# Attention's division moved beside the attention, and a last stage without transpositions

## What was changed

In attention, after each step, a DMA spreads the four rows of sums over 128 partitions (`dens_out`). After every second step four DMAs move the 16 context rows of each head of the odd slot into the empty half of the blocks of the even slot (`close_up`), DVE takes the reciprocals of both steps' sums (`invert`), a DMA writes them to device memory, and in the next step another reads them back, broadcast over the 16 rows of each head, into the freed odd slot (`inverse_in`). POOL multiplies the closed-up slot by them in two halves (`divide`). So a division follows its attention by up to two steps; the last pair's lies in the expert stage. The rows of `w_o` are reordered on the host to fit the closed-up layout.

In the expert stage DVE adds the bias to the input rows in place, 16 additions, one at every third tile from tile 20.

In the last stage PE projects straight from `ctxT`. All 32 loads of expert rows are issued at once, into the odd slots of `ctxT` and into room left by `w_gu`; the small loads of weights go away, since scales are read from `weight` where it lies. ACT scales the second expert row, DVE adds the projection and then the first row (scaled in the same instruction), POOL adds the second row, and the sum is stored from where it lies.

```diff
--- before.py
+++ after.py
@@ -131,6 +131,8 @@
 SOFTMAX_AT = (1, 5)
 MAP_FROM = 5
 MAP_UNITS = (6, 7, 8, 9)
+INVERT_AT = 8
+DIVIDE_AT = (4, 5)
 
 
 def item_orders():
@@ -589,6 +591,8 @@
     mrest = sb("mrest", [P, 4 * KT])
     msplit = sb("msplit", [P, 3, 4 * KT], BF16)
     mparts = sb("mparts", [12 * KT, 2, P], BF16)
+    dens = sb("dens", [P, 2, S // 32])
+    inverse = sb("inverse", [P, 2, S // 32])
     ident_b = sb("ident_b", [P, P], BF16)
     room, early = keep["w_gu_room"], keep["route"]
     rank_of, tile_no, reset, ones, tri = (early[name] for name in ("rank_of", "tile_no", "reset", "ones", "tri"))
@@ -630,6 +634,8 @@
     exp_ready = sem("exp_ready")
     both_ready = sem("both_ready")
     routed = sem("routed")
+    den_in, inv_set, inv_out, inv_in = sem("den_in"), sem("inv_set"), sem("inv_out"), sem("inv_in")
+    closed, scaled = sem("closed"), sem("scaled")
 
     RING = 2
 
@@ -752,6 +758,43 @@
             act.wait_ge(stored["parts"][q], 16 + 16 * NC)
         act.wait_ge(stored["p3"], 2 + 4 * NC)
 
+    def dens_out(sp, q):
+        sp.wait_ge(ctx_taken, 1 + 2 * (q + 1))
+        if q >= 1:
+            sp.wait_ge(den_in, 16 * q)
+        if q >= 2:
+            sp.wait_ge(inv_set, q // 2)
+        sp.dma_start(dens[:, q % 2, :], keep["ctxT"][HD:P:32, q, :]).then_inc(den_in, 16)
+    def close_up(sp, p):
+        for h in range(4):
+            sp.dma_start(keep["ctxT"][32 * h + HD:32 * (h + 1), 2 * p, :], keep["ctxT"][32 * h:32 * h + HD, 2 * p + 1, :]).then_inc(closed, 16)
+    def inverse_out(sp, p):
+        sp.wait_ge(inv_set, p + 1)
+        for k in range(2):
+            sp.dma_start(scratch["inverse"][p][k:8:2], inverse[:, k, :]).then_inc(inv_out, 16)
+    def inverse_in(sp, p):
+        sp.wait_ge(inv_out, 16 * 2 * (p + 1))
+        sp.wait_ge(closed, 16 * 4 * (p + 1))
+        sp.dma_start(keep["ctxT"][:, 2 * p + 1, :],
+                     scratch["inverse"][p].rearrange("g (a t) -> g a t", a=1).to_broadcast([8, HD, S])).then_inc(inv_in, 16)
+    def invert(dve, p):
+        dve.wait_ge(den_in, 16 * 2 * (p + 1))
+        if p >= 1:
+            dve.wait_ge(inv_out, 16 * 2 * p)
+        dve.reciprocal(inverse[:, :, :].rearrange("p k c -> p (k c)"), dens[:, :, :].rearrange("p k c -> p (k c)")).then_inc(inv_set, 1)
+    def divide(pool, p, half):
+        part = slice(CH * half, CH * (half + 1))
+        wait_apart(pool, inv_in, 16 * (p + 1))
+        pool.tensor_tensor(keep["ctxT"][:, 2 * p, part], keep["ctxT"][:, 2 * p, part], keep["ctxT"][:, 2 * p + 1, part], ALU.mult).then_inc(scaled, 1)
     def on_sync(sp):
         load_quad(sp, scratch, heads, 0, 2)
         for i in range(2):
@@ -766,12 +809,20 @@
             if has(3):
                 sp.wait_ge(pv_done, PRING + NU * t)
                 load_quad(sp, scratch, heads, *quad(b, hq, 3))
+            if t >= 3 and t % 2 == 1:
+                inverse_in(sp, t // 2 - 1)
+            if t >= 1:
+                dens_out(sp, t - 1)
+            if t >= 2 and t % 2 == 0:
+                close_up(sp, t // 2 - 1)
             if t == B * NQ - 3:
                 sp.wait_ge(pv_done, PRING + NU * t)
                 for e in range(NE):
                     sp.dma_start(keep["w_down"][:, e * DH:(e + 1) * DH], ins["w_down"][:, e * DH:(e + 1) * DH]).then_inc(keep["w_down_in"], 16)
             if t > 0 and has(1):
                 maxima_rows(sp, t + 1, (hq + 1) % NQ)
+            if t >= 2 and t % 2 == 0:
+                inverse_out(sp, t // 2 - 1)
             if t == B * NQ - 2:
                 sp.wait_ge(entries_out, 16 * 2 * NT)
                 sp.dma_start(keep["places"][:, :, :].rearrange("p s c -> p (s c)"), scratch["map"].rearrange("(p s) c -> p (s c)", p=P)).then_inc(keep["places_in"], 16)
@@ -789,6 +840,8 @@
                 if j == NU and not has(1):
                     continue
                 mask_unit(NU * t + j, j % NU)
+                if t >= 3 and t % 2 == 1 and j in DIVIDE_AT:
+                    divide(pool, t // 2 - 1, DIVIDE_AT.index(j))
                 if (t, j) == FIRST_ROWS:
                     wait_apart(pool, pv_done, PRING + NU * (B * NQ - 2))
                     wait_apart(pool, keep["places_in"], 16)
@@ -1000,6 +1053,8 @@
                     dve.memset(cpsum[:, :], 0.0).then_inc(cleared, 1)
                 if p % 2 == 1:
                     next(route, None)
+                if t >= 2 and t % 2 == 0 and p == INVERT_AT:
+                    invert(dve, t // 2 - 1)
 
         steps(dve, body)
 
@@ -1111,7 +1166,8 @@
         steps(pe, body)
 
     ahead = {"RING": RING, "m_taken": m_taken, "maxima_rows": maxima_rows, "split_maxima": split_maxima, "max_item": max_item, "turned": turned, "products": products, "first_scores": first_scores,
-             "junk": junk, "pv_done": pv_done, "ctx_taken": ctx_taken, "routed": routed}
+             "junk": junk, "pv_done": pv_done, "routed": routed,
+             "dens_out": dens_out, "close_up": close_up, "inverse_out": inverse_out, "inverse_in": inverse_in, "invert": invert, "divide": divide, "scaled": scaled}
     return {"sync": on_sync, "gpsimd": on_gpsimd, "scalar": on_scalar, "vector": on_vector, "tensor": on_tensor}, ahead
 
 
@@ -1134,13 +1190,20 @@
     gu_ready, gate_ready, hT_ready, w_ready = sem("gu_ready"), sem("gate_ready"), sem("hT_ready"), sem("w_now_ready")
     yp_ready, y_ready = sem("yp_ready"), sem("y_ready")
 
-    done = {"y_out": y_out, "xT_ready": xT_ready, "hT_ready": hT_ready, "y_ready": y_ready, "yp_ready": yp_ready, "w_ready": w_ready, "tp": tp, "gu": gu, "ctx_taken": attention["ctx_taken"]}
+    bias_set = sem("bias_set")
+    LAST = B * NQ // 2 - 1
+    FIRST_BIAS = 20
+    done = {"bias_set": bias_set, "y_out": y_out, "xT_ready": xT_ready, "hT_ready": hT_ready, "y_ready": y_ready, "yp_ready": yp_ready, "w_ready": w_ready, "gu": gu, "scaled": attention["scaled"], "routed": attention["routed"]}
 
     def on_sync(sp):
         sp.sem_inc(y_free, RR)
         sp.wait_ge(attention["pv_done"], PRING + NU * B * NQ)
+        attention["dens_out"](sp, 2 * LAST + 1)
+        attention["close_up"](sp, LAST)
         sp.dma_start(last_weights["w_o"][:, :, :], ins["w_o"]).then_inc(last_weights["in"], 16)
         sp.dma_start(last_weights["bias"][:, :], ins["bo"].partition_broadcast(P)).then_inc(last_weights["in"], 16)
+        attention["inverse_out"](sp, LAST)
+        attention["inverse_in"](sp, LAST)
         x_rows = ins["x"].rearrange("(g p) d -> p g d", p=P)
         for g in range(0, NT, KT):
             sp.dma_start(last_weights["x"][:, g:g + KT], x_rows[:, g:g + KT, :]).then_inc(last_weights["x_in"], 16)
@@ -1168,6 +1231,8 @@
             scatter(s)
             if s + AHEAD < NST:
                 gather(s + AHEAD)
+            if s in (10, 12):
+                attention["divide"](pool, LAST, (s - 10) // 2)
 
     def xT_copy(act, s):
         act.wait_ge(tp_ready, s + 1)
@@ -1212,6 +1277,13 @@
 
             e = dve.value_load(keep["tile_expert"][0:1, s:s + 1], min_val=0, max_val=NE - 1)
             dve.tensor_copy(w_now[s % 2].rearrange("p a c -> p (a c)"), w_gu[:, ds(e * DH, DH)].rearrange("p a c -> p (a c)")).then_inc(w_ready, 1)
+        def with_bias(n):
+            x = last_weights["x"][:, 2 * n:2 * n + 2, :]
+            dve.wait_ge(last_weights["in"], 32)
+            dve.wait_ge(last_weights["x_in"], 16 * (NT // KT))
+            dve.tensor_tensor(x, x, last_weights["bias"][:, :].rearrange("p (a d) -> p a d", a=1).to_broadcast([P, 2, D]), ALU.add).then_inc(bias_set, 1)
 
         dve.wait_ge(keep["w_gu_in"], 16 * NE)
         dve.wait_ge(attention["routed"], 1)
@@ -1223,6 +1295,10 @@
             dve.tensor_tensor(hT[:, s % 2].rearrange("p a t -> p (a t)"), gu[:, s % 2, HID:2 * HID], gate[:, s % 2], ALU.mult).then_inc(hT_ready, 1)
             if s + 2 < NST:
                 weights(s + 2)
+            if s == 4:
+                attention["invert"](dve, LAST)
+            if s >= FIRST_BIAS and (s - FIRST_BIAS) % 3 == 0 and (s - FIRST_BIAS) // 3 < NT // 2:
+                with_bias((s - FIRST_BIAS) // 3)
 
     def on_tensor(pe):
         def expert_of(s):
@@ -1266,187 +1342,82 @@
 def combine(nc, ctx, ins, scratch, keep, last_weights, before, out):
 
 
...
     sem = lambda name: ctx.enter_context(nc.semaphore(name))
     NP = NT // 2
...
+    LAG = 3
+    w_o, w_in, acc = last_weights["w_o"], last_weights["in"], last_weights["x"]
+    done_w = Room(keep["w_gu"][:, :, :].rearrange("p e h -> p (e h)"))
+    yk = [keep["ctxT"][:, 2 * n + 1].rearrange("p (k t d) -> p k t d", k=2, d=D) for n in range(NP // 2)] + [done_w([P, 2, 2, D]) for _ in range(NP // 2)]
+    proj = before["gu"]
+    loaded = [sem(f"loaded{i}") for i in range(NP)]
+    out_done = sem("out_done")
+    proj_ready, acc_ready, first_ready, second_ready, pair_done = (sem(name) for name in ("proj_ready", "acc_ready", "first_ready", "second_ready", "pair_done"))
+    flat = lambda a: a.rearrange("p t d -> p (t d)")
```

(113 more changed lines are left out.)

## The program it belongs to

```python
x = L0_attn_x                                    # (4, 1024, 256) float32
xn = _layernorm(x)
x = x + attn(xn, Wq, Wk, Wv, Wo, bo) + ffn(xn, router_logits, gating_einsum, linear, per_expert_scale, router_scale)

def attn(x, ...):                                # 16 heads of 16, causal, ALiBi
    q, k, v = heads(x @ Wq), heads(x @ Wk), heads(x @ Wv)
    scores = jnp.einsum('bhqd,bhkd->bhqk', q, k)
    scores = jnp.where(causal, scores, -1e30) + slopes[:, None, None] * (j - i)
    w = softmax(scores / sqrt(16))
    ctx = jnp.einsum('bhqk,bhkd->bqhd', w, v).reshape(b, s, e)
    return ctx @ Wo + bo

def ffn(x, ...):                                 # 8 experts, 2 for each token
    weights = probs / renorm                     # router softmax over the chosen two
    gate_out = ragged_dot(sorted_xs, w_gate)     # 256 -> 2 * 256
    activation = gelu(gate_out[:, 0, :]) * gate_out[:, 1, :]
    expert_outputs = ragged_dot(activation, linear)
    return sum over the two choices of weight * expert_output
```

## Where the time went without the edit

| | us |
|---|---|
| median of 3 runs | 838.39 |
| lowest and highest | 838.31, 838.89 |
| profiled execution, its own time | 839.31 |
| its span in the profile | 837.6 |
| PE busy | 780.9 (93%) |
| DVE busy | 546.2 (65%) |
| ACT busy | 495.3 (59%) |
| POOL busy | 431.2 (51%) |

### Profiler output for the unedited kernel

The page is one execution under the profiler, slowest core; times in us unless marked ns, Lnnn a source line. Parts: engine busy times, 40 slices in busy tenths (PEclk is TensorE's granted clock), DMA queues, the critical chain, the costliest instruction groups (busy, mean ns, idle before and its releaser), DMA issues.

```text
span 837.6 us, 18004 instructions
## 1 busy us (share of the span) xinstructions
PE 780.9 (93%) x6316; PEld 483.2 (58%) x6316; DVE 546.2 (65%) x1454; ACT 495.3 (59%) x1064; POOL 431.2 (51%) x560
## 2 busy tenths in 40 slices
PE   4989999999999999999999999889998899899896
PEld 2545554444444444444444443379887888898795
DVE  3548879999999888887888886023333333333587
ACT  2655567777777777777777778843322323233475
POOL 6746542232222654465445622446666666665697
PEclk9999999999999999999999999999999999999998
DMA  8785562421122313231223210172222222222586
GB/s 197 244 262 182 163 195 60 149 78 36 46 78 77 85 46 104 76 102 46 87 77 103 86 45 6 40 242 98 78 88 75 84 84 75 82 83 77 160 263 202
DMA packets 72689, 91.32 MB, mean 109 GB/s; under 512 B 15900, under 2 KB 53404, under 8 KB 72540
## 3 DMA queue, kind: packets, MB, share of 16 engines
q1 hardware_dynamic: 63736, 71.48, 28.4%
q0 software_dynamic: 8864, 18.69, 7.1%
HBM read 59.30 MB, written 30.42 MB: 107 GB/s over the span
## 4 chain that ended last, share of the span: by engine, by line
PE 70%; issue 5%; ACT 4%; DVE 3%; DMA 1%; POOL 1%; another core or an unknown queue 0%; DVEq 0%; POOLq 0%
PE banks L1079 16%; PE banks L734 16%; PE banks L1237 13%; PE banks L726 12%; PE banks L1246 6%; ACT probs L1017 3%; PE banks L1372 3%; PE banks L1355 2%; PE banks L1179 1%; DVE probs L1223 1%; PE banks L1362 1%; DMA stacks<-xn_rows,places 1%; DVE junk L688 1%; ACT probs L1195 1%; DVE stacks L1437 0%
## 5 line engine op out<-in xcount | busy, mean ns | idle before, releaser
L688 DVE CUSTOM_DVE_ANT_0 junk<-banks,mask 128x128 bf16<-128x128 f32 (+7 forms) x512 | 359.3, 753 | 61.2 <-issue 51.0
L1017 ACT ACTIVATE probs<-banks 128x512 f32<-128x512 f32 x576 | 310.6, 607 | 99.3 <-PE banks L734 95.0
L734 PE MATMUL banks<-stacks 105*128 105x512 bf16 (+3 forms) x768 | 199.2, 328 | 8.9 <-issue 6.0
L726 PE MATMUL banks<-stacks 102*128 102x512 bf16 (+3 forms) x768 | 172.9, 326 | 3.2 <-issue 2.5
L818 POOL TENSOR_SCALAR_AFFINE_SELECT probs<-probs 128x512 f32<-128x512 f32 x128 | 80.3, 646 | 104.5 <-ACT probs L1017 99.1
L1223 DVE TENSOR_TENSOR probs<-banks,probs 128x256 f32<-128x256 f32 x71 | 30.1, 424 | 157.5 <-ACT probs L1195 120.0
L734 PEld LDWEIGHTS banks<-stacks 105*128 105x128 bf16 x768 | 65.5, 97 | 103.2 <-ACT probs L1017 40.4
L1079 PE MATMUL banks<-probs,ctxT 128*17 128x256 f32 (+2 forms) x1920 | 114.4, 360 | 2.0 <-DVE banks L1000 1.1
L726 PEld LDWEIGHTS banks<-stacks 102*128 102x128 bf16 x768 | 69.6, 97 | 73.1 <-DVE maxima L688 12.1
L1157 POOL DMA_INDIRECT expert_rows<-stacks,places x71 | 77.2, 1087 | 66.5 <-ACT stacks L1200 51.6
L1195 ACT ACTIVATE probs<-banks 128x256 f32<-128x256 f32 x71 | 27.4, 386 | 119.4 <-PE banks L1237 88.5
(11 more groups left out here) (128 smaller groups left out, 833.8 us busy)
## 6 DMA issues: line engine op xcount, KB each, us to landing
stacks<-qk_parts SPq DMA_DIRECT2D x192, 128.0 KB
qk_parts<-ctxT SPq DMA_DIRECT2D x32, 384.0 KB, 3.3
w_gu<-expert_rows SPq DMA_DIRECT2D x32, 256.0 KB, 3.2
w_gu<-in_x SPq DMA_DIRECT2D x8, 512.0 KB, 5.9
xn_rows<-probs SPq DMA_DIRECT2D x8, 512.0 KB, 4.6
w_gu<-in_w_gu SPq DMA_DIRECT2D x8, 512.0 KB
stacks<-in_x SPq DMA_DIRECT2D x4, 1024.0 KB
out<-stacks SPq DMA_DIRECT2D x16, 256.0 KB, 2.5
```

What stands on the lines that cost most here:

```text
L688: last = dve.tensor_tensor_reduce(junk[:, n % RING, c:c + w], mpsum[:, slot, c:c + w], keep["mask"][:, S - w:S], 1.0, 3 * NEG, ALU.add, AL ...
L726: last = pe.matmul(mpsum[:, slot, at + c:at + e], qs[hq][0:R_MAX, h, qt * P:(qt + 1) * P], ks[hq][0:R_MAX, h, c:e], start=True, stop=True)
L734: last = pe.matmul(score_bank(("S", n, h))[:, c:c + w], ks[hq][:, h, kt * P:(kt + 1) * P], qs[hq][:, h, q0:q0 + w], start=True, stop=True)
L1017: act.activation(probs[:, u % PRING, h], score_bank(("S", n, h)), ACT.Exp, scale=SCALE).then_inc(exp_done, 1)
```

## Measured

The edit cost 0.8% of the run time.

The changed kernel takes 844.49 us (median of 11 runs, 841.04 to 850.45) against 838.31 us for the kernel before (11 runs, 837.16 to 841.06). The ratio is 1.008, 95% interval 1.0055 to 1.0106: 0.8% slower, and more spread from run to run.

A forecast was written before the change was run, and what follows sets the result against it. The prediction took the DMAs to bound the last stage once PE's transposing was gone: 838.4 us, less 11.6 us gained there, plus 1 us for delayed engines elsewhere, gives 827.8 us, range 822.5 to 833 us.

The forecast's parts named there:

- PE would need 28 us in the last stage instead of being its bound: Last stage: without 1.31 us of transposition per pair, PE needs 16 x 1.73 = 28 us, ending near 805 us.
- The transfers then bound the stage, 41 us: Last stage: DMAs bound it, estimated 39 to 42 us without small weight loads; from 782 us, 41 us lead to 823 us.
- the 11.6 forecast: Last stage: the span ends at 826 us instead of 837.6, 11.6 us gained.
- DVE follows along with 1.0 us for the first rows: Last stage: per pair DVE takes 0.69 us for projection and 1.0 us for first rows, 27 us beside 28 of loads.
- POOL and DVE have idle time where the work is put, and the products come where no mask is due, so I charge 1 us: Outside the last stage: 16 POOL products, 16 DVE bias additions, small DMAs and 8 reciprocals delay engines 1 us in all.
- The strongest other way that was named: Products delay masks PE awaits, or slow DVE, by their full 20.4 us, giving about 847 us; slower had chance 0.04.

## Afterwards

### Why the prediction was wrong

The forecast was 827.8 us (822.5 to 833), faster by 1.3%; the measured time is 844.49 us, slower by 0.8%.

**The main cause of the outcome.** In steps 3, 5, 7, 9 and 11 of attention's 16 the broadcast of the reciprocals is issued behind 12 loads of query and key rows, which take SP 8.6 us to issue. It lands some 15 us into the step. POOL, which works in order, waits there 8.6 to 8.9 us at its product, and the split of the maxima behind it comes late. PE waits about 2 us for it in each of five steps, 11.7 us with a short sixth wait that was there before, and after some of these waits its clock is lower for a while. Attention ends 22.6 us later, at 571.5 us instead of 548.9. With the two issues exchanged, the broadcast first, attention took 398.3 us from the end of its first step instead of 418.6, against 396.5 before the change, and the kernel took 826.19 us where the kernel before took 833.74 us on the same chip, a ratio of 0.9914 instead of 1.008 (the changed kernel itself was measured on another chip, beside its own kernel before). With the same products at the same place but no wait for the broadcast the ratio was 0.9907.

**"PE would need 28 us in the last stage instead of being its bound": right.** Its 128 projections took 29.3 us, with 0.2 us of idle time before them.

**"The transfers then bound the stage, 41 us": too high, and not the only limit.** The same 12.59 MB take 38.3 us at full share. Fewer packets (the small loads of weights are gone) and loads no longer mixed with stores can both be the reason; no run parts them. The stage from the experts' last product to the end fell from 60.4 to 43.8 us, 16.6 us and not the 11.6 forecast. It was 43.8 to 44.1 us in all five kernels that have it. The Trainium skill, DMA: Bandwidth & Descriptors, section Specifications, puts the limit of device memory for a core at about 358 GB/s, as half of what two cores share. Here one core ran: from 815 us on the loads went at 345 to 374 GB/s, mostly at 345 to 353, and the stores that follow at 376 to 385 GB/s. The stores lie above the figure, and there the measurement decides.

**"DVE follows along with 1.0 us for the first rows": too low.** The scaled additions took 724 to 859 ns each, two for a pair. With the 0.68 us of the projection DVE took 2.03 us for a pair, where the rows came each 1.5 us: it was busy almost without a pause from 810.8 to 841.4 us, 7 us beyond the last rows, and POOL waited for it before each of its 16 additions. The transfers, loads and then stores, were busy until 843 us, so DVE paced the stage as much as they did. The term was mis-sized (1.69 us a pair in the forecast, 2.03 measured); that the stage still came out shorter than forecast is luck on this side.

**"POOL and DVE have idle time where the work is put, and the products come where no mask is due, so I charge 1 us": the step that failed.** In place of the 1 us attention took 22.6 us more and the experts 3.1 us. The idle time was there. With the same products and no wait for the broadcast attention took 398.2 us from the end of its first step, and with the broadcast issued first 398.3 us, where it took 396.5 before the change and 395.4 with no division at all: under 3 us for everything that was put there. DVE was not slowed either: the instructions that find the maxima took 752 ns in the mean in attention, 753 before. What was not asked is when the second factor, the reciprocals, lands, and what stands behind the product on POOL. POOL's idle time before the split (127 us in all in the kernel before, 15 waits on DVE) looks like slack, but it ends exactly when DVE has the last maximum, and the split is then due at once: a wait of POOL for something else must end some 3 us ahead of that point, since the products take 2.5 us. The broadcast missed it: it landed at 220.4 us, when DVE had just found the last maximum, and the two products then came first. The Trainium skill, TensorE: Matmul & The Clock Gate, gives the queues of ScalarE, VectorE and GpSimd as strict FIFO in its table at the head; the trace agrees, the split with its inputs ready starts at 223.06 us, when the second product ends.

**The strongest other way that was named was not the one that came.** It had the products themselves hold up the masks, or slow DVE, for 20 us. Its 847 us lie near the measured time, but by another way: the products with no wait cost attention 1.7 us. A cost of the products' place was seen where they were moved behind the split, to units (ninths of a step) in which POOL also issues two indirect transfers each: there steps 6, 8, 10 and 12 grew to 29.6 to 31.9 us, and the ratio was 1.0024. PE's waits for masks stayed at 1.8 us in all even there, so that it came by the masks is not shown. Either place cost about as much as the last stage gives; with the early place and the broadcast issued first it did not.

**The clock.** Before the change no stretch of attention from 140 us on has a granted clock under 0.97. After it, the waits at 224, 398 and 457 us are each followed by some microseconds at 1.2 GHz (3-us stretches at 0.79 and 0.64, at 0.81 and 0.62, at 0.50 and 0.95), each worth at most about 1.7 us; those at 281 and 340 us are not. The steps with such a fall are the ones that lost 3.7 to 3.8 us, the others lost 2.1 to 2.2 us: some 2 us of stall in each, and 1.6 us more in the three where the clock fell. A fourth fall, at 566 to 572 us (0.68 and 0.75), lies in the last step, which is 1.1 us longer than before. Since a fall follows some waits and not others, this can also be why the changed kernel spreads over 9.4 us from run to run where the kernel before spreads over 3.9; that was not tested. In the Trainium skill, TensorE: Matmul & The Clock Gate, the section HAM oscillation describes such a fall in a kernel that waits for DMA between groups of matmuls: TensorE is throttled again during the wait and starts the next group at 1.2 GHz. Here three of the five waits were followed by one.

**The experts' 3.1 us.** The forecast put nothing for them. Before the change SP loaded the 4 MB of input rows right after attention, at 549.8 us; after it they stood behind the last pair's reciprocals and were loaded from 590.8 us on, beside the experts' gathers. PE then waited 5.6 us for one tile's rows (1.2 us before), and the stage has two falls of the clock (599 to 605 and 758 to 764 us) where it had one, each worth at most 1.7 us. With the division left out the loads were issued at 548.7 us, the longest such wait was 1.1 us, and the stage took 224.3 us although the 16 bias additions were in it. So these show no cost. The late loads were not moved by themselves, so their share is not measured.

**What stays open.** Steps 6, 8, 10 and 12 of the changed kernel lose 5.4 us together. Step 4 loses only 0.1 us; POOL's transfers of slots and the loads of the experts' weights begin with step 5. Where the later steps lose it, PE, DVE and ACT stand still at once for 1 to 2.5 us (at 371 us, for one), and the trace names no releaser that fits. The loss is gone, but for 0.6 us in step 6 of one of them, in both runs that take POOL's wait away, so it depends on it, but how was not found.

### What to carry to other kernels

Work put into an engine's idle time must be judged by its slowest input and by the instruction behind it: ask when each operand lands, counting what the issuing queue has ahead of it, and when the next instruction on that engine falls due. Issue a small transfer that an in-order engine waits for ahead of bulk loads that nobody needs for several steps, and don't put a wait in front of bulk loads that would otherwise run in a quiet stretch. Idle time that ends in a wait on the critical engine's chain is slack only up to that moment, and each stall that reaches TensorE may cost again through its clock, as three of five did here.

### What was not expected of the hardware

The issue alone was a large part of the delay: 12 loads took SP 8.6 us, 0.6 us each and one of them 1.5, so a DMA behind a dozen others is issued that late.

While the broadcast of 512 KB was alone or nearly alone in flight, the DMA engines were half busy, first in the changed kernel, then with the broadcast issued ahead of the loads:

```profile
215.00:217.00 2.00, 2.00 (x29) 0.85 (x28) 2.00 (x7) 1.23 (x3) 0.00 (x0) 1.00 0.49 145
217.00:219.00 2.00, 2.00 (x17) 0.81 (x20) 2.00 (x8) 1.62 (x4) 0.00 (x0) 1.00 0.52 131
```

```profile
200.00:202.00 2.00, 2.00 (x29) 1.06 (x30) 1.97 (x7) 1.94 (x4) 0.61 (x2) 1.00 0.51 145
```

Its outermost dimension is 8, one for each group of 16 partitions. By the Trainium skill, DMA: Bandwidth & Descriptors, section Rules for kernel authors, an outermost dimension of fewer than 16 confines a DMA to at most that many engines, which would be 8 of 16 here; the shares of 0.49 to 0.52 agree. A layout with 16 or more outermost was not tried.
